# Last graph layer: TensorE forms target-minus-node for four steps, ScalarE squares 512 columns, and PSUM holds three groups of sums

**Trace summary.** The page is one execution under the profiler, slowest core; times in us unless marked ns, Lnnn a source line. Parts: engine busy times, 40 slices in busy tenths (PEclk is TensorE's granted clock), DMA queues, the critical chain, the costliest instruction groups (busy, mean ns, idle before and its releaser), DMA issues. The chain is left out here.

```text
span 3591.3 us, 39225 instructions
## 1 busy us (share of the span) xinstructions
PE 2347.4 (65%) x11273; PEld 1796.7 (50%) x11274; DVE 2323.1 (65%) x5431; ACT 1312.5 (37%) x3317; POOL 2571.6 (72%) x2563
## 2 busy tenths in 40 slices
PE   1894003666656898892666997995766663567776
PEld 0221002444435776672665665664555553566776
DVE  4997854777766666657994443337888873245666
ACT  0001222333322232321222332333333325689997
POOL 5777777777776777762887777777777767777770
PEclk9997555555557778875666998995555555677777
DMA  5102543444432222221223549544443436122221
GB/s 109 26 14 52 161 114 95 128 131 133 133 106 53 63 63 67 60 62 34 82 80 98 155 147 116 158 137 121 116 117 112 116 89 178 34 54 63 68 71 54
DMA packets 276744, 338.37 MB, mean 94 GB/s; under 512 B 66162, under 2 KB 162165, under 8 KB 276509
## 3 DMA queue, kind: packets, MB, share of 16 engines
q1 hardware_dynamic: 200946, 296.09, 26.7%
q0 software_dynamic: 75584, 39.74, 8.9%
HBM read 185.99 MB, written 150.00 MB: 94 GB/s over the span
## 5 line engine op out<-in xcount | busy, mean ns | idle before, releaser
L2327 PE MATMUL banks<-l_terms,l_hot 128*128 x2350 | 398.7, 349 | 205.9 <-POOLq L2271 111.1
L419 POOL DMA_INDIRECT dest_ring<-x,dst_index x392 | 408.6, 1042 | 155.7 <-issue 118.8
L2275 POOL DMA_INDIRECT l_terms<-table,table_index x392 | 420.2, 1072 | 136.6 <-issue 112.4
L2327 PEld LDWEIGHTS banks<-l_terms,l_hot 128*128 128x128 f32 x2350 | 386.8, 262 | 218.5 <-issue 218.5
L419 POOL DMA_INDIRECT l1a_ring<-table,table_index x392 | 398.0, 1015 | 135.0 <-issue 119.2
L419 POOL DMA_INDIRECT l2b_ring<-table2b,table_index x392 | 386.2, 985 | 126.4 <-issue 119.3
L419 POOL DMA_INDIRECT l_ring<-table,src_index x392 | 381.0, 972 | 126.1 <-issue 119.1
L419 POOL DMA_INDIRECT l2a_ring<-table,table_index x392 | 373.3, 952 | 122.5 <-issue 118.2
L2294 ACT ACTIVATE l_squares<-l_count,l_targets 128x128 bf16<-128x128 f16 x1175 | 358.9, 388 | 8.3 <-DVEq L2346 3.5
L1183 PE MATMUL banks<-ident,l_n_rows 128*128 128x128 f32 x196 | 53.1, 426 | 261.4 <-ACT l_n_rows L1151 261.4
L2360 DVE TENSOR_REDUCE l_t<-banks 128x256 f32<-128x512 f32 x98 | 67.1, 685 | 234.1 <-PE banks L2327 230.0
(11 more groups left out here) (401 smaller groups left out, 6456.3 us busy)
## 6 DMA issues: line engine op xcount, KB each, us to landing
table<-dest_table SPq DMA_DIRECT2D x49, 264.0 KB, 3.4
l_n_h<-table SPq DMA_DIRECT2D x49, 264.0 KB, 3.1
dest_xin<-x SPq DMA_DIRECT2D x49, 256.0 KB, 3.0
l_n_x<-x SPq DMA_DIRECT2D x49, 256.0 KB, 4.1
nodes_after<-l_n_x SPq DMA_DIRECT2D x49, 256.0 KB
table<-l_n_out SPq DMA_DIRECT2D x49, 256.0 KB, 2.8
l1a_attr<-edge_attr SPq DMA_DIRECT2D x49, 256.0 KB, 3.2
edge_gaps<-l1a_gap SPq DMA_DIRECT2D x49, 256.0 KB
```

What stands on the lines that cost most here:

```text
L419: pool.indirect_dma_start(out=ring[:, slot, q, :], out_offset=None, in_=table, in_offset=bass.IndirectOffsetOnAxis(ap=index[:, n * Q + q:n ...
L2275: pool.indirect_dma_start(out=term(c, 0)[:, q * F:(q + 1) * F], out_offset=None, in_=k.t3, in_offset=bass.IndirectOffsetOnAxis(ap=k.table_ ...
L2327: last = pe.matmul(k.banks[:, bass.ds(out[n], PARTS * F)].rearrange("p (t f) -> p t f", t=PARTS), hot[:, b % HOTS, n, :], data, start=Fals ...
```

**Starting point.**

| what | value |
|---|---|
| time, median of 3 runs | 3591.28 us (3581.59 to 3591.63) |
| profiled execution | 3593.12 us; its span 3591.3 us |
| last stage in the span | from about 3000 us to the end; last gather issued at about 3500 us |
| TensorE, busy in the span | 2347.4 us, 65%; mean granted clock 0.701 |
| TensorE idle before steps, waiting for the clear of PSUM (L2364) | 15.3 us in 5 waits, longest 3.2 us |
| TensorE idle before steps, waiting for one-hots (L2302) | 56.7 us in 29 waits, longest 3.5 us |
| VectorE idle before draining, waiting for steps (L2360) | 230.0 us in 57 waits, longest 17.5 us |
| Square, 128 columns (L2294) | 1175 times, 358.9 us busy |
| Relu, 1024 columns (L2302) | 146 times, 165.7 us busy |

**Task.**

```python
dst = jnp.minimum((100000 * jax.random.uniform(key, (50000,)) ** 2.0).astype(jnp.int32), 99999)
dst = dst[jnp.argsort(dst, stable=True)]
...
def _L3_gnn_ref(feature, src, dst, W, bias):
    src_all, dst_all = jnp.concatenate([src, loops]), jnp.concatenate([dst, loops])
    deg = jnp.maximum(jax.ops.segment_sum(ones, dst_all, num_segments=n), 1.0)[:, None]
    inv_sqrt_deg = jax.lax.rsqrt(deg)
    h = jnp.einsum('ni,oi->no', feature * inv_sqrt_deg, W)
    agg = jax.ops.segment_sum(h[src_all], dst_all, num_segments=n)
    return jax.nn.relu(agg * inv_sqrt_deg + bias)
...
x = x + _L3_gnn_ref(jnp.maximum(_layernorm(x), 0.0), src, dst, L3_gnn_W, L3_gnn_bias)
```

**Modification.** Targets are no longer turned into columns for ScalarE's bias. TensorE writes target minus node number for four steps (a quad) into one of two PSUM banks by two bf16 matmuls of 512 columns: edges by a spread identity, and ones by the negated node numbers. ScalarE squares 512 columns of PSUM at once. The quads for block b + 2 stand between the steps of block b. The two banks leave 24 columns for sums, three units in place of four, and the plan's column numbers go modulo 24. In the drain, values stay in unused parts of the unit's PSUM; the copy to the output tile now precedes the clear, which is a bitwise AND with zeros in place of a memset.

```diff
 HOTS = 2
 PARTS = 3
 UNIT = 8
-WINDOW = 32
+WINDOW = 24
+QUAD = 4
 FAR = 1.0e30
 EPS = 1e-5
 SLOPE = 0.2
...
     order.settle(dve.tensor_copy(plan.rows[:, 0, :], plan.tiles[:]))
     order.settle(dve.tensor_tensor(k.step_node[:], plan.number[:], plan.tiles[:], ALU.subtract))
     order.settle(dve.tensor_copy(plan.unit[:], k.step_node[:]))
-    order.note(dve.tensor_scalar(plan.outs[:], plan.unit[:], WINDOW - 1, 7, ALU.bitwise_and, ALU.logical_shift_left))
+    order.note(dve.tensor_scalar(plan.outs[:], plan.unit[:], 7, None, ALU.logical_shift_left))
     order.settle(dve.tensor_scalar(plan.unit[:], plan.unit[:], UNIT.bit_length() - 1, None, ALU.arith_shift_right))
+    order.settle(dve.tensor_scalar(plan.place[:], plan.unit[:], 171.0, None, ALU.mult))
+    order.settle(dve.tensor_scalar(plan.place[:], plan.place[:], 9, None, ALU.arith_shift_right))
+    order.settle(dve.tensor_scalar(plan.place[:], plan.place[:], float(WINDOW * P), None, ALU.mult))
+    order.note(dve.tensor_tensor(plan.outs[:], plan.outs[:], plan.place[:], ALU.subtract))
     order.note(dve.tensor_scalar(plan.unit[:], plan.unit[:], 1.0, None, ALU.add))
     order.note(dve.tensor_scalar(k.step_node[:], k.step_node[:], float(P), None, ALU.mult))
     order.note(dve.tensor_scalar(plan.rows[:, 1, :], plan.rows[:, 0, :], 1, 2, ALU.bitwise_and, ALU.logical_shift_left))
...
 
     nc, d, NC = k.nc, k.d, k.NC
     BASES, UNITS = 3, k.TN // UNIT
+    PARTS_OF_HOT, QUADS = -(-k.STEPS // UNIT), -(-k.STEPS // QUAD)
     WIDTH = PARTS * SPAN
     with ExitStack() as ctx:
         sb = allocator(k, ctx, "l3")
         terms = sb("terms", [P, NC * WIDTH + SPAN])
         is_end = sb("is_end", [P, NC * Q])
         count = sb("count", [P, P], F16)
-        targets = sb("targets", [P, k.PLANS * P])
+        edges16 = sb("edges16", [P, k.PLANS, P], BF16)
+        ident16 = sb("ident16", [P, P], BF16)
+        minus_node = sb("minus_node", [3, QUAD, P], BF16)
+        apart = [k.bank[6], k.bank[7]]
         rows = sb("rows", [k.BLOCKS, STEP], I32)
         outs = sb("outs", [k.BLOCKS, STEP], I32)
         chunk = sb("chunk", [k.BLOCKS, STEP], I32)
...
         node_steps = sb("node_steps", [UNITS, UNIT], I32)
         one = sb("one", [P, 1])
         zeros = sb("zeros", [P, LINE], BF16)
+        nothing = sb("nothing", [P, PARTS * F])
         node_isd = sb("node_isd", [P, k.JN])
         squares = sb("squares", [P, STEP, P], BF16)
         hot = sb("hot", [P, HOTS, STEP, P])
...
                 act.wait_ge(*k.lists_loaded.at(8))
                 act.wait_ge(*k.prepared.at(1))
                 act.activation(node_isd[:], node_isd[:], ACT.Sqrt, bias=one[:], scale=1.0).then_inc(k.node_rooted.sem, 1)
-                act.wait_ge(*k.turned_used.at(1))
-                parts = -(-k.STEPS // UNIT)
-                for part in range(parts + 1):
-                    if part < parts:
+                for part in range(PARTS_OF_HOT + 1):
+                    if part < PARTS_OF_HOT:
                         if part >= 2:
                             act.wait_ge(*k.hot_half.at(part - 1))
-                        for n in range(part * UNIT, min((part + 1) * UNIT, k.STEPS)):
-                            last = act.activation(squares[:, n % STEP, :], count[:], ACT.Square, bias=targets[:, n:n + 1], scale=-1.0)
-                        last.then_inc(k.squared.sem, 1)
+                        for quad in range(part * UNIT // QUAD, min((part + 1) * UNIT // QUAD, QUADS)):
+                            act.wait_ge(*k.hot_made.at(quad + 1))
+                            at = slice(quad * QUAD % STEP, quad * QUAD % STEP + QUAD)
+                            act.activation(squares[:, at, :], apart[quad % 2].rearrange("p (s n) -> p s n", n=P), ACT.Square
+                                           ).then_inc(k.squared.sem, 1)
                     if part:
                         first, b = (part - 1) * UNIT, (part - 1) * UNIT // STEP
                         at = slice(first % STEP, first % STEP + min(UNIT, k.STEPS - first))
                         if b >= HOTS:
                             act.wait_ge(*k.merged.at(b - HOTS + 1))
-                        act.wait_ge(*k.squared.at(part))
+                        act.wait_ge(*k.squared.at(min(part * UNIT // QUAD, QUADS)))
                         act.activation(hot[:, b % HOTS, at, :], squares[:, at, :], ACT.Relu, bias=one[:], scale=-1.0
                                        ).then_inc(k.hot_half.sem, 1)
 
             @block.tensor
             def _(pe):
                 pe.wait_ge(*k.lists_loaded.at(8))
-                for g in range(k.PLANS):
-                    last = pe.transpose(k.banks[:, g * P:(g + 1) * P], shifted[:, g * P:(g + 1) * P], k.ident[:])
-                last.then_inc(k.turned.sem, 1)
-                pe.wait_ge(*k.turned_used.at(1))
-                for bank in k.bank:
+                def apart_of(quad):
+
+                    at = quad * QUAD % P
+                    if quad >= 2:
+                        pe.wait_ge(*k.squared.at(quad - 1))
+                    pe.matmul(apart[quad % 2], edges16[:, quad * QUAD // P, :], spread(ident16[:, at:at + QUAD], QUAD, P),
+                              start=True, stop=False)
+                    pe.matmul(apart[quad % 2], k.ones3[:], minus_node[:], start=False, stop=True).then_inc(k.hot_made.sem, 1)
+
+                pe.wait_ge(*k.turned.at(1))
+                for bank in k.bank[0:WINDOW * P // LINE]:
                     pe.matmul(bank, zeros[:, 0:P], zeros[:], start=True, stop=True)
                 pe.sem_inc(k.drained.sem, WINDOW // UNIT)
+                quads = STEP // QUAD
+                for quad in range(2 * quads):
+                    apart_of(quad)
                 for b in range(k.BLOCKS):
                     steps = min(STEP, k.STEPS - b * STEP)
                     moving = load_list(pe, f"row{b}", rows[b:b + 1, 0:steps], (NC - 1) * WIDTH + SPAN - F)
...
                         last = pe.matmul(k.banks[:, bass.ds(out[n], PARTS * F)].rearrange("p (t f) -> p t f", t=PARTS),
                                          hot[:, b % HOTS, n, :], data, start=False, stop=True,
                                          skip_group_check=True)
+                        quad = (b + 2) * quads + n // QUAD
+                        if n % QUAD == QUAD - 1 and n + 1 < steps and quad < QUADS:
+                            apart_of(quad)
                     last.then_inc(k.merged.sem, 1)
+                    if steps == STEP and (b + 3) * quads - 1 < QUADS:
+                        apart_of((b + 3) * quads - 1)
 
             @block.vector
             def _(dve):
                 order = k.dve
                 order.enter(dve)
                 order.note(dve.memset(zeros[:], 0.0))
+                order.note(dve.memset(nothing[:], 0.0))
                 order.note(dve.memset(one[:], 1.0))
                 order.settle(dve.memset(terms[:, NC * WIDTH:], 0.0))
                 dve.sem_inc(k.prepared.sem, 1)
                 dve.wait_ge(*k.lists_loaded.at(8))
+                order.note(dve.memset(minus_node[:], 0.0))
+                order.note(dve.tensor_copy(ident16[:], k.ident[:]))
+                order.settle(dve.tensor_scalar(edges16[:].rearrange("p g n -> p (g n)"), shifted, -1.0, float(P), ALU.max, ALU.min))
+                order.settle(dve.tensor_scalar(minus_node[0:1, :, :], count[0:1, :].unsqueeze(1).to_broadcast([1, QUAD, P]),
+                                               -1.0, None, ALU.mult))
+                dve.sem_inc(k.turned.sem, 1)
                 order.settle(dve.tensor_scalar(is_end[:], k.inv_sqrt_deg[:].rearrange("p c q -> p (c q)"), 0.0, None, ALU.is_gt))
-                dve.wait_ge(*k.turned.at(1))
-                for g in range(0, k.PLANS, 4):
-                    width = min(4, k.PLANS - g) * P
-                    order.settle(dve.tensor_copy(targets[:, g * P:g * P + width], k.bank[g // 4][:, 0:width]))
-                dve.sem_inc(k.turned_used.sem, 1)
                 for c in range(NC):
                     dve.wait_ge(*k.own_loaded[c % SLOTS].at(c // SLOTS + 1))
                     at = term(c, 2).rearrange("p (q f) -> p q f", f=F)
...
                     place, c, half = u % (WINDOW // UNIT), u // 2, u % 2
                     sums = k.banks[:, place * UNIT * P:(place + 1) * UNIT * P].rearrange("p (n w) -> p n w", w=P)
                     nodes = slice(u * UNIT, (u + 1) * UNIT)
-                    now = t[:, u % RING, :, :]
+                    now, own = t[:, u % RING, :, :], sums[:, :, PARTS * F:]
                     done = dve.value_load(node_steps[u:u + 1, UNIT - 1:UNIT], min_val=1, max_val=k.BLOCKS)
                     dve.wait_ge(k.merged.sem, done)
-                    order.settle(dve.tensor_reduce(now, sums[:, :, 0:2 * F].rearrange("p n (t f) -> p n f t", t=2), AX, ALU.add))
-                    order.settle(dve.tensor_tensor(now, now, spread(node_isd[:, nodes], UNIT, F), ALU.mult))
```

(18 more changed lines are left out.)

**Forecast.** ScalarE paced the late stage; after the change the narrower window was to decide, with TensorE waiting for drains: about 9.8 us a block for 7.0 over the last 58 blocks, 160 us more. Predicted 3750 us, range 3640 to 3860.

**After the run.** Run time went up by 12.0%.

The changed kernel takes 4020.24 us (median; 4009.77 to 4023.89), against 3591.26 us: a ratio of 1.120 (95% interval 1.117 to 1.123), slower by 429 us. It lies far above the range of the prediction.

What follows compares the result with a forecast made beforehand.

Steps and rivals of the forecast that it cites:

- the price of a block on TensorE: Late last-stage blocks: 7.5 us work plus 3.9 us wait if waiting, 6 us otherwise; average about 9.8 us for 7.0.
- price for half clock: Last stage, TensorE at clock 0.50: steps of 6.0 us a block, with the quads an estimated 9 us.
- 0.38 us a step at clock 0.50: Last stage, TensorE's steps alone: 0.38 us each at clock 0.50, 6.0 us a block; 0.22 us at 1.00.
- The quads' columns: TensorE gets eight matmuls of 512 columns a block, about 0.40 us each in mixed clock, 3.2 us a block.
- the estimate of 5.5 us: Last stage, TensorE's block of steps with quads at full clock: an estimated 5.5 us.
- the window: Late blocks, three units: the next block needs a just-finished unit in a third of mid-stage blocks, nearly all at the end.
- The forecast of about 3.9 us: Waiting late block: drain with AND and earlier copy about 3.5 us, plus about 0.4 us to restart; TensorE idles.
- ScalarE is relieved: Late last stage: four Squares of 512 columns at about 0.58 us replace sixteen of 128, about 2.6 us less a block.
- TensorE, kept busy by the quads: Strongest way to the other side: clock 1.00, drains seldom bind, 5.5 us blocks, end about 3545 us; faster 0.10.

**Why the prediction was wrong in size and right in direction.**

**The main cause.** The second matmul of each quad uses 3 rows of the array, between matmuls that use all 128. In the changed kernel TensorE's granted clock is then 0.50 from about 2970 us to about 4003 us, even where it is busy for 93.7 us of 100, and weights are loaded late on both sides of that matmul. With 128 rows in it and nothing else changed, the kernel took 3780.54 us in place of about 4020, at a clock near 0.81. That is a ratio of 1.057 for 1.120, or 226 of the 429 us. With 64 rows it took 4024.04 us, with 65 rows 3783.86 us. So of the counts tried here, 3 and 64 rows give the slow kernel and 65 and 128 the faster one: what decides is whether the matmul uses more than 64 rows.

The Trainium skill bears on this in TensorEngine Tiling (Array Packing), Tiling Modes: the array can be set up as tiles of 128, 64 or 32 rows, and changing the mode drains TensorE. The traces agree on the late loads: 161.9 us of idle ahead of the second matmul's loads with 64 rows, 1.0 us with 65. That a matmul of 3 or 64 rows runs in another mode is inferred from the step between 64 and 65 rows; no run shows it otherwise. What such a break does to the clock that page doesn't say.

**The step that failed** is the price of a block on TensorE. The prediction took the clock to fall only behind idle time, and so gave a waiting block 7.5 us of work and another one 6 us, half clock and full clock mixed. Measured, a late block takes 10.77 us to its merge and 11.7 us with its last quad, all at 0.50, and a waiting block comes 14.84 us after the one ahead of it, where the prediction had 7.5 us of work and 3.9 us of wait, 11.4 us. Even its price for half clock, 9 us, was too low: a group of four steps and a quad takes 2.91 us (3701.04 to 3703.95 us in the trace after), hence 11.7 us for four. Three things make up the 2.7 us:

- The steps, about 0.8 us. The prediction read 0.38 us a step at clock 0.50 by counting all records of a window, also those that lie only partly in it. In that window (3573 to 3576 us before) records start 0.213 us apart, two to a step: 0.43 us a step, 6.8 us a block and not 6.0.
- The quads' columns, about 0.4 us. At clock 0.50 a quad whose second matmul has 128 rows takes 0.85 us (3512.59 to 3513.44 us below), 3.4 us a block and not 3.0.
- The held loads, about 1.4 us. With 3 rows a quad adds 1.2 us to four steps (2.91 less 4 x 0.43), 0.35 us more than with 128 rows. The prediction had no term for this.

```profile
3512.59 0.64 PE L2326 MATMUL banks<-l_ident,l_edges 128*128 128x512 bf16 x1
3513.01 0.64 PE L2328 MATMUL banks<-l_minus_node,l_ones_all 128*128 128x512 bf16 x1
3513.44 1.36 PE L2349 MATMUL banks<-l_terms,l_hot 128*128 x8
```

At full clock the estimate of 5.5 us was sound: with 128 rows such a group takes 1.30 us at clock 1.00, 5.2 us a block. And with 128 rows the whole kernel took 3780.54 us, inside the forecast's 3640 to 3860 us. So what the sum lacked was the matmul of few rows, in its held loads and above all in the clock that stayed at 0.50. An estimate: 294 quads at 0.35 us are about 100 us, so that at most this much of the 226 us is the held loads' own time, and the rest is put down to the clock.

**Right: the window.** The prediction said that with three units a late block needs a unit that the block just merged had finished, so that drain and steps alternate. With the window of 24 alone the kernel before took 3714.23 us, 138 us more, with 50 waits of 3.4 us as a rule, 173.9 us in all. The changed kernel has 49 such waits, 158.0 us. The forecast of about 3.9 us from one block's merge to the next block's start was near the 4.07 us of the trace after.

**Right: ScalarE is relieved, and nothing comes of it.** Four Squares of 0.60 us stand for sixteen of 128 columns, and all Squares take 175.4 us where they took 358.9 us. But TensorE, busy for 73 us of 100 where ScalarE was busy for 99, was close behind, and it got the work.

**Right as a risk, and it did not come:** TensorE, kept busy by the quads, holds its full clock and ends with the gathers at 3545 us. It was kept busy, for 93.7 us of 100 early in the stage, and the clock stayed at 0.50.

**The sum.** In ratios to the kernel before: the window 0.038; 128-row quads, the new drain and ScalarE's part, 0.057 less 0.038, 0.018; few rows in the second matmul 0.120 less 0.057, 0.063. At 3591 us these are about 138, 66 and 226 us. With the quads left out from the third block on, the changed kernel took 3712.61 us, 2 us from the window alone, so the middle term is the quads, and the new drain and ScalarE's part together come to next to nothing. Each term is taken with those ahead of it in place; the quads with the wide window were not run.

**What stays open.** Why the clock stays at 0.50. In the last stage late loads and the low clock came together with 3 and 64 rows, and both were gone with 65 and 128. But neither matmuls of few rows nor late loads are enough by themselves. In an earlier stage, before the change, 31 matmuls of 3 rows in 100 us run at clock 1.00, and the loads at them are late on both sides as well (group, window, then two loads from the timeline):
```profile
L1313 PE MATMUL banks<-b_parts,ones 3*128 3x512 bf16 x31 | 10.2, 381 | 0.0
```
```profile
2000.00:2100.00 100.00, 93.97 (x540) 66.79 (x539) 47.12 (x110) 39.00 (x86) 75.72 (x80) 1.00 0.51 155
```
```profile
2004.31 0.09 PEld L1313 LDWEIGHTS banks<-b_parts,ones 3*128 3x128 bf16 x1 [0.76 <-issue]
2004.63 0.97 PEld L1874 LDWEIGHTS banks<-w2lr,l2a_hidden 128*128 128x128 f32 x8 [0.23 <-issue]
```
That is no fewer than in the changed kernel's last stage, which has 28 in the 100 us from 3450 us, at clock 0.50:
```profile
L2327 PE MATMUL banks<-l_minus_node,ones 3*128 3x512 bf16 x28 | 16.9, 602 | 0.0
```
In the earlier stage the clock also rises from 0.50 to 1.00 with such matmuls among the work: it is 0.53 from 2200 to 2207 us, where two of them run, and 1.00 from 2207 to 2220 us, where four do. The two stages differ in what stands between such matmuls and in how they are spaced (in the earlier stage two of three stand side by side). Which of these counts was not tested.

**What to carry to other kernels.**

Before work is moved to TensorE, price it at both clocks, and look at the rows of each new matmul: a matmul of few rows put regularly between full ones can cost more than its columns, and rows of zeros that fill the array may be cheaper, as they were here (3780.54 us for 4020.24 us). A window of buffers must hold what the next block writes and the units that the last block has just finished; one unit fewer shows as a wait of a whole drain in most late blocks. When the engine that sets the pace is relieved, look first at how far behind the next one is, and what it is given.

**What was not expected of the hardware.**

One row of the array made a difference of 240 us: 4024.04 us with 64 rows and 3783.86 us with 65, with the same columns, count and result. A busy TensorE isn't always granted its full clock: 93.7 us busy in 100 at 0.50, and 65.1 us busy at 0.81 with the same steps and quads at 128 rows. Yet in another stage, with 31 matmuls of 3 rows in 100 us, it is busy for 94.0 us at 1.00.
